# Which engine issues the later stack loads of an attention, and where in its order

## The diff under test

The stack loads of pairs 2 to 7 are issued by the sync engine: those of pair 2 behind the maxima of group 0 and ahead of the store of the last expert's rows, those of pairs 3 to 7 behind the maxima of groups 1, 3, 5, 7 and 9. Pairs 0 and 1 stay with GpSimd. Each pair has a semaphore of its own. GpSimd's own issues of pairs 2 to 7 are gone.

```diff
--- before.py
+++ after.py
@@ -255,8 +255,10 @@
         s_y, s_yT, s_yb, s_yr, d_y = sem("s_y"), sem("s_yT"), sem("s_yb"), sem("s_yr"), sem("d_y")
         d_gather = [sem(f"d_gather{b}") for b in range(B)]
         s_wy, s_comb = sem("s_wy"), sem("s_comb")
-        d_stack = [sem(f"d_stack{n}") for n in range(4)]
+        d_stack = [sem(f"d_stack{n}") for n in range(2)]
         d_ones = [sem("d_ones0"), sem("d_ones1")]
+        d_later = [sem(f"d_later{n}") for n in range(2, PAIRS)]
+        FIRST_PAIRS = 2
         s_vz, s_vslot = sem("s_vz"), sem("s_vslot")
         s_smax, s_red, s_mhi, s_msplit = sem("s_smax"), sem("s_red"), sem("s_mhi"), sem("s_msplit")
         s_mT, s_mev = sem("s_mT"), sem("s_mev")
@@ -356,6 +358,21 @@
             for kt in range(KT):
                 eng.dma_start(rows[kt * REST:(kt + 1) * REST, 2, 0:P],
                               xd_d[bass.ds(e * CAP + WHOLE, REST), kt * P:(kt + 1) * P]).then_inc(rows_sem(e), 16)
+
+        def stack_sem(p):
+            return d_stack[p] if p < FIRST_PAIRS else d_later[p - FIRST_PAIRS]
+
+        def load_stack(eng, p, sides=(0, 1)):
+
+            b = p // 2
+            for which in sides:
+                for r, part in enumerate((Q_TERMS, K_TERMS)[which]):
+                    src = parts_d[b, which, part][p % 2 * P:(p % 2 + 1) * P, :].rearrange(
+                        "(h m c) s -> h c m s", h=2, c=HD)
+                    for half in range(2):
+                        lo = half * HALF_ROWS
+                        dst = stack[lo + r:lo + MAX_ROW:NTERM, b % 2, which, p % 2 * HG:(p % 2 + 1) * HG, :]
+                        eng.dma_start(dst.bitcast(F32), src[half]).then_inc(stack_sem(p), 16)
 
         LOADS_W, LOADS_SMALL = 4, 1
         STACK_LOADS = 4 * NTERM
@@ -426,9 +443,20 @@
                         sp.dma_start(dst.bitcast(F32), mrow[at:at + 2 * TB, g % 2, :].bitcast(F32)).then_inc(d_mrow[g % 2], 16)
 
             load_max(0)
+            wait_used(sp, 3, E - 1)
+            for n in range(4, RING):
+                sp.wait_ge(d_parts[n], 16)
+            load_stack(sp, 2)
             store_rows(E - 1)
             for g in range(1, GROUPS):
                 load_max(g)
+                if g % 2 and 3 <= g // 2 + 3 < PAIRS:
+                    p = g // 2 + 3
+                    if p > 3:
+                        sp.wait_ge(s_exp, 16 * (p - 3))
+                        for n in range(4 * (p // 2 % 2), 4 * (p // 2 % 2) + 4):
+                            sp.wait_ge(d_parts[n], 32)
+                    load_stack(sp, p)
                 if g % GPB == 3 and g > GPB:
                     b = g // GPB - 1
                     sp.wait_ge(s_acc, 4 * b + 4)
@@ -493,18 +521,6 @@
             split_low(2, 0)
             split_low(3, 0)
 
-            def load_stack(p, sides=(0, 1)):
-
-                b = p // 2
-                for which in sides:
-                    for r, part in enumerate((Q_TERMS, K_TERMS)[which]):
-                        src = parts_d[b, which, part][p % 2 * P:(p % 2 + 1) * P, :].rearrange(
-                            "(h m c) s -> h c m s", h=2, c=HD)
-                        for half in range(2):
-                            lo = half * HALF_ROWS
-                            dst = stack[lo + r:lo + MAX_ROW:NTERM, b % 2, which, p % 2 * HG:(p % 2 + 1) * HG, :]
-                            pool.dma_start(dst.bitcast(F32), src[half]).then_inc(d_stack[p % 4], 16)
-
             def load_ones(b):
 
                 for half in range(2):
@@ -571,11 +587,11 @@
                 expert(e)
                 if e in (1, 2):
                     pool.wait_ge(s_y, 1)
-                    load_stack(0, (e - 1,))
+                    load_stack(pool, 0, (e - 1,))
                 if e == 2:
                     load_ones(0)
                 if e in (4, 5):
-                    load_stack(1, (e - 4,))
+                    load_stack(pool, 1, (e - 4,))
                 if e == 2:
                     pool.memset(vslot[:, 0, :, :, HD:HD + 1], 1.0).then_inc(s_vz, 1)
                     pool.memset(vslot[:, 1, :, :, 0:1], 1.0).then_inc(s_vz, 1)
@@ -617,7 +633,6 @@
             wait_used(pool, 3, E - 1)
             for n in range(4, RING):
                 pool.wait_ge(d_parts[n], 16)
-            load_stack(2)
             load_ones(1)
             for g in range(GROUPS):
                 p, u = divmod(g, 2)
@@ -630,12 +645,6 @@
                     context_low(p - 1)
                 if g in GATHER_AT:
                     gather(GATHER_AT.index(g))
-                if u == 0 and 3 <= p + 2 < PAIRS:
-                    if p > 1:
-                        pool.wait_ge(s_exp, 16 * (p - 1))
-                        for n in range(4 * ((p + 2) // 2 % 2), 4 * ((p + 2) // 2 % 2) + 4):
-                            pool.wait_ge(d_parts[n], 32)
-                    load_stack(p + 2)
                 if u == 1:
                     normalise(g - 1)
                 if g in COMBINE_AT:
@@ -1291,7 +1300,7 @@
             def first_max(n, e):
 
                 if n == 0:
-                    pe.wait_ge(d_stack[0], 16 * STACK_LOADS)
+                    pe.wait_ge(stack_sem(0), 16 * STACK_LOADS)
                 if n > 1:
                     pe.wait_ge(s_red, n - 1)
                 if n % 2:
@@ -1448,7 +1457,7 @@
             for g in range(MAXED):
                 p, u = divmod(g, 2)
                 if u == 0 and p + 1 < PAIRS:
-                    pe.wait_ge(d_stack[(p + 1) % 4], 16 * STACK_LOADS * ((p + 1) // 4 + 1))
+                    pe.wait_ge(stack_sem(p + 1), 16 * STACK_LOADS)
                 if g == 0:
                     pe.wait_ge(d_ones[0], 32)
                 if g == GPB:
```

## The program it belongs to

```python
xn = _layernorm(x)
qkv = (xn @ Wqkv_w.T + Wqkv_b).reshape(b, s, 3, 16, 16)
q, k, v = qkv[:, :, 0], qkv[:, :, 1], qkv[:, :, 2]
scores = einsum('bthd,bshd->bhts', q, k) / sqrt(16)
attn = softmax(scores, axis=-1)
ctx = einsum('bhts,bshd->bthd', attn, v).reshape(b, s, d)
attention = ctx @ out_w.T + out_b
# experts: top-1 of 8, capacity 320 rows each
dispatch = einsum('tec,th->ech', sec_mask_f, tokens)
h = gelu(einsum('ech,ehi->eci', dispatch, wi))
ans = einsum('tec,ech->th', combine_weights, einsum('eci,eih->ech', h, wo))
return x + attention + ans
```

## The kernel as it stood

| what | value |
|---|---|
| median of 3 runs | 368.13 us (366.86 to 368.53) |
| profiled execution, its own time | 366.49 us |
| its span in the profile | 364.7 us |
| TensorE busy | 350.4 us (96%) |
| VectorE busy | 274.2 us (75%) |
| ScalarE busy | 251.1 us (69%) |
| GpSimd busy | 201.0 us (55%) |
| stack loads issued by GpSimd | 96, 48.9 us busy, 3.6 us to landing |

### Its profile

How to read it: one execution, slowest core, us unless ns; L and a number is a source line. 1 busy time by engine, 2 the same in 40 slices (tenths; PEclk the granted TensorE clock), 3 DMA queues, 4 the chain that set the end, 5 groups by cost and what they waited for, 6 DMA issues and landing times.

```text
span 364.7 us, 6698 instructions
## 1 busy us (share of the span) xinstructions
PE 350.4 (96%) x2515; PEld 237.4 (65%) x2515; DVE 274.2 (75%) x382; ACT 251.1 (69%) x344; POOL 201.0 (55%) x281
## 2 busy tenths in 40 slices
PE   7999998999999999999989999999999999999895
PEld 7879777999999989899953333443444344444233
DVE  3996664644738686856579999999999999999424
ACT  1656764765856556575746787887878978787890
POOL 3104747174383335443253467896888859868530
PEclk9999999999999999999999999999999999999999
DMA  7479978997877467752134233072622518010011
GB/s 244 136 281 322 343 250 281 393 323 259 230 228 210 151 202 197 246 143 79 39 92 129 59 95 84 10 168 61 152 84 70 126 42 212 24 53 11 1 61 58
DMA packets 37052, 56.03 MB, mean 154 GB/s; under 512 B 4238, under 2 KB 23964, under 8 KB 37020
## 3 DMA queue, kind: packets, MB, share of 16 engines
q1 hardware_dynamic: 28528, 34.54, 28.5%
q0 software_dynamic: 7264, 19.87, 20.3%
q10 hardware_dynamic: 1228, 1.19, 1.0%
HBM read 37.37 MB, written 17.83 MB: 151 GB/s over the span
## 4 chain that ended last, share of the span: by engine, by line
PE 81%; DVE 8%; ACT 3%; issue 2%; DMA 2%; POOL 2%; ACTq 0%; SPq 0%; DVEq 0%; POOLq 0%
PE ps L1132 15%; PE ps L1419 14%; PE ps L1134 13%; PE ps L1133 13%; PE ps L1287 10%; PE ps L1401 10%; PE ps L1127 4%; DVE negm L1006 3%; ACT probs L817 2%; DMA acc<-in_L_attn_hidden_states 2%; PE ps L1436 1%; DVE stats L848 1%; POOL acc L603 1%; DVE xT_l L890 1%; DMA xd_even<-slots_scratch 1%
## 5 line engine op out<-in xcount | busy, mean ns | idle before, releaser
L1006 DVE TENSOR_REDUCE negm<-ps 128x2 f32<-128x1024 f32 x128 | 150.0, 1212 | 11.4 <-PE ps L1287 9.9
L817 ACT ACTIVATE probs<-ps 128x1024 f32<-128x1024 f32 x128 | 127.2, 1023 | 30.8 <-PE ps L1401 29.4
L469 POOL TENSOR_TENSOR wo_l<-raw_wo,wo_h 128x1024 fp32r<-128x1024 f32 x16 | 38.4, 2406 | 64.5 <-ACT wo_h L695 64.5
L1419 PE MATMUL ps<-probs,vslot 128*32 128x512 f32 (+1 forms) x584 | 66.7, 528 | 0.3 <-ACT probs L817 0.3
L1287 PE MATMUL ps<-stack 48*128 48x512 f32 x256 | 56.9, 451 | 1.8 <-DVE negm L1006 1.3
L1401 PE MATMUL ps<-stack 50*128 50x512 f32 x256 | 58.2, 461 | 0.4 <-ACT probs L817 0.2
L1032 DVE TENSOR_TENSOR hidden<-g,hidden 128x640 fp32r<-128x640 f32 x28 | 29.4, 1052 | 38.1 <-ACT hidden L772 37.8
L1401 PEld LDWEIGHTS ps<-stack 50*128 50x128 f32 x256 | 23.3, 183 | 42.5 <-DVE negm L1006 20.8
L506 POOL DMA_DIRECT2D stack<-parts_scratch x96 | 48.9, 525 | 0.4 <-PE ps L1134 0.4
L1287 PEld LDWEIGHTS ps<-stack 48*128 48x128 f32 x256 | 23.5, 184 | 27.8 <-ACT probs L817 17.1
L1132 PE MATMUL ps<-xdT_h,wi_h 128*128 128x320 f32 x128 | 40.1, 314 | 0.8 <-DVE xdT_l L953 0.8
(11 more groups left out here) (174 smaller groups left out, 624.3 us busy)
## 6 DMA issues: line engine op xcount, KB each, us to landing
stack<-parts_scratch POOLq DMA_DIRECT2D x96, 128.0 KB, 3.6
raw_wi<-in_L_ffn_wi SPq DMA_DIRECT2D x16, 512.0 KB, 4.6
raw_wo<-in_L_ffn_wo SPq DMA_DIRECT2D x16, 512.0 KB, 4.9
parts_scratch<-parts SPq DMA_DIRECT2D x16, 512.0 KB, 6.5
slots_scratch<-zeros POOLq DMA_DIRECT2D x1, 2560.0 KB, 10.1
acc<-in_L_attn_hidden_states SPq DMA_DIRECT2D x4, 512.0 KB, 5.4
expert_rows_scratch<-y_rows SPq DMA_DIRECT2D x8, 256.0 KB, 2.2
out<-acc SPq DMA_DIRECT2D x3, 512.0 KB, 3.0
```

The source lines that it names most:

```text
L469: pool.tensor_tensor(piece(k, wi_l, wo_l), piece(k, raw_wi, raw_wo), piece(k, wi_h, wo_h).bitcast(F32), ALU.subtract).then_inc(w_lo[k], 1)
L817: act.activation(probs[:, st, HP * pr:HP * pr + HP, :], ps[:, 2 * slot:2 * slot + 2, :], ACT.Exp, scale=SCALE).then_inc(s_exp, 1)
L1006: dve.tensor_reduce(negm[:, g % 2, c:HG * TB:8], ps[:, slot:slot + 2, :], AX_X, ALU.max, negate=True).then_inc(s_red, 1)
L1419: last = pe.matmul(ps[32 * j:32 * j + 32, 6, col], vslot[:, u, st, j, :], probs[:, st, HP * pr + side, col], start=(st == 0), stop=(st == ...
```

## Expected

The prediction took TensorE to bound the attention from about 220 us on. It added 1.4 us for TensorE's stall to 368.1 us, giving 369.5 us, 8 times in 10 between 367.3 and 371.5.

## Measured

Run time went up by 1.8%.

The kernel became slower: 373.84 us in the median of 6 executions (373.56 to 374.85) against 367.57 us of the kernel before (366.55 to 368.53). The ratio on record is 1.0179, with a 95% interval from 1.0155 to 1.0203; the quotient of the two medians is 1.0171. The profiled executions have spans of 371.8 us after and 364.7 us before, 7.1 us apart.

What follows compares the result with a forecast made beforehand.

Steps and rivals of the forecast that it cites:

- The place and the mechanism of the wait: Start of the attention: pair 2's loads delay the maxima rows of group 1, landing near 200.1 us, so TensorE stalls.
- TensorE bounds the rest: From about 220 us on, TensorE bounds the attention, busy for all 20.00 us of a 20 us stretch.
- the issuing taken from GpSimd is worth nothing: In the attention, about 6 us of GpSimd per pair is removed, with nothing expected from it in the end.
- the later loads have time to spare: Behind group 1, pair 3 adds little, and later loads have a whole group of spare time.
- six stack loads that GpSimd loses: In the attention, GpSimd loses its issuing of six stack loads and is not on the bounding path.
- The way to a faster time that the prediction named: Sync issues take about 0.5 us, group 1's maxima land in time, GpSimd's last combination comes forward: 367.2 us; faster by over 0.5%: 0.12.
- the length of the wait: Before the scores of group 1, TensorE stalls for about 1.9 us, or 1 to 1.5 us with shorter issues.
- the issue of a stack load at the 0.64 us of a maxima row: On the sync engine, 0.64 us per stack issue, about 7.6 us for pair 2's twelve, up to 194.3 us.
- From issue to landing: For the maxima rows of group 1, some 2.2 us, as for the store of rows on the same engine.
- The slack of 2.6 us: Before: last maxima row of group 1 landed near 195.6 us, TensorE began its scores at 198.16; this slack is used up.
- round 1.9 down to 1.4: The stall before group 1's scores, about 1.9 us, or 1 to 1.5 with shorter issues, entered the sum as 1.4 us.
- 368.1: Starting time in us for the whole kernel, to which the prediction added 1.4 us.

## Review

### Why the prediction was wrong

**The main cause.** The forecast was 369.5 us, 1.4 more than before; measured were 373.84 us, above the given range of 367.3 to 371.5. The twelve stack loads of pair 2 were put in the sync engine's order ahead of the store of the last expert's rows and of four small loads, the maxima rows of group 1, which TensorE needs next. The engine took 9.80 us to issue them, so the maxima rows of group 1 were issued 6.63 us later (198.08 instead of 191.45 us). TensorE waited 3.73 us for them, its clock fell from 2.4 to 1.2 GHz about 2 us into the wait and stayed there for about 10 us, and that cost another 3.3 us. With only pair 2's loads in that place the kernel took 374.6 us, as slow as the whole change; with all of the change's loads on the sync engine but pair 2 behind those maxima it took 368.37 us, and 366.4 to 367.0 us in executions at full clock, against 366.65 us of the kernel before.

**What was right.** The place and the mechanism of the wait: the prediction named the maxima rows of group 1 behind pair 2's loads, and the trace has the wait there. That TensorE bounds the rest, and that the issuing taken from GpSimd is worth nothing: it lost 36.9 us of busy time, and with pairs 3 to 7 alone on the sync engine, and 30.9 us less for GpSimd, the kernel took 367.39 us, a ratio of 1.0004 (0.9982 to 1.0026). That the later loads have time to spare held but for a small collision in that kernel, a wait of 0.35 us. The prediction speaks of six stack loads that GpSimd loses; it loses those of six pairs, 72 loads. The way to a faster time that the prediction named, issues of 0.5 us on the sync engine and an earlier last combination, did not come: the last combination still stands behind a wait for VectorE, and moved with everything else (from 333.14 to 340.22 us).

**The step that was mis-sized: the length of the wait.** The prediction had 1.9 us and used 1.4; it was 3.73. It took the issue of a stack load at the 0.64 us of a maxima row, 7.6 us for twelve. Elsewhere in the attention that holds (7.62 us for pair 3, 7.64 us for pair 2 in its later place), but here twelve took 9.80 us, where GpSimd had taken 6.04 for the same batch. The chain of waits after shows where three of them were longer (L375 is a stack load; the last line is the way of the last maxima row of group 1 to TensorE):

```profile
187.09 0.59 SPq L375
187.72 1.14 SPq L375
188.90 1.14 SPq L375
190.09 0.59 SPq L375
...
193.28 0.60 SPq L375
193.92 1.65 SPq L375
195.62 0.60 SPq L375
...
200.19 1.73 DMA stack<-mrow
```

Two of 1.14 us and one of 1.65 us make up the 2.2 us; with pair 2 alone on the sync engine three issues were long in the same places (1.09, 1.13 and 1.69 us). Longer batches are not bound to this place: pair 7's took 8.42 us, pair 3's took 8.43 with pairs 3 to 7 alone on the sync engine, and pair 2's took 8.66 with the wait filled. What the long issues waited for no row says, and no run tried it. From issue to landing the prediction assumed 2.2 us, taken from the store of rows; the last maxima row took 1.73, so that erred a little to the other side. The slack of 2.6 us that it gave the rows in the kernel before is not shown, as TensorE never waited for them there. To round 1.9 down to 1.4 for issues that might be shorter was a hedge to the wrong side.

**The step that was missing: the clock.** The sum had no term for what the idle stretch does to TensorE. The trace shows it: clock 1.00 up to 200 us, 0.57 in the stretch of the wait from 200 to 202, 0.50 up to 210, 0.74 in the next microsecond and 1.00 behind it. The half clock held for about 8.5 us of work behind the wait, and the matmuls in it took up to twice their time where TensorE is the bound, so the lag grew from 3.8 to 7.1 us. In a kernel with the wait filled by 60 products that nobody uses the clock stayed at 1.00 behind it, and the kernel took 370.32 us in the median of its executions at full clock. The section "What's actually happening" of the page "TensorE: Matmul & The Clock Gate" of the Trainium skill says that "the default state is throttled, and activity releases the throttle", with the two levels 1.2 and 2.4 GHz. With that the trace agrees: half clock 2 us into the idle stretch, full clock again behind 8.5 us of work.

**The sum again.** 366.65 us (the kernel before at full clock) and 3.7 for the wait and 3.3 for the clock make 373.7; measured were 373.84. The two medians are only 6.3 us apart (367.57 and 373.84), as the median before lies between its quicker and its slower executions, 366.55 to 368.53 us. The forecast started from 368.1, a median of three, which brought it nearer to the result than its loss of 1.4 us was. With the wait alone it would have been 370.3, inside the range that was given. The range was too narrow above, because it held only errors of the issue time and nothing that a wait sets off behind it.

### What to carry to other kernels

An engine that issues DMAs is a queue: before a batch is moved to it, list what stands behind the batch, and ask when each of these is needed, not only when the batch itself is needed. Here the loads of pair 2 are needed only by group 2, and put behind the four small transfers for group 1 they cost nothing that these runs can show. A wait of TensorE of some microseconds in a stage that it bounds can be priced twice, once as the wait and once as the matmuls at half clock behind it; here these were 3.7 and 3.3 us. A wait of 0.35 us in the same place, with pairs 3 to 7 alone on the sync engine, left the clock at 1.00.

### What the runs showed of the hardware

- The same kind of load took GpSimd 0.51 us to issue (6.17 us for twelve) and the sync engine 0.63 us (7.62 us for twelve), and 0.82 in the worst batch (9.80 us); the batch in that same place took GpSimd 0.50 (6.04 us). The section "SWDGE vs HWDGE vs iDMA" of the page "DMA: Bandwidth & Descriptors" of the Trainium skill calls the path of the sync engine the one of "faster setup". Of the issuing time this case's traces show the opposite.
- The landing time of a small load was not fixed: from its issue on the last maxima row of group 1 took 1.73 us in the change, and 5.03 us with pairs 3 to 7 alone on the sync engine, where GpSimd had issued twelve stack loads just before it and the sync engine issued twelve more right behind it. With GpSimd's loads alone (the kernel before), and with the sync engine's alone behind the rows (pair 2 put behind them), TensorE did not wait for these rows. How the two together delay them is not shown.
- TensorE's clock fell about 2 us into an idle stretch of 3.7 us in the change, and only 0.3 us behind the end of an equally long one with pair 2 alone on the sync engine; the half clock lasted until 8.5 and 7.1 us behind the end of the wait.
- The kernel before took 368.49 us instead of 366.65 in 7 of 20 executions, with a mean clock of 0.995, and none of these was profiled. The one execution at 0.995 that was, with the wait filled, has a spell at half clock from about 192.5 to 196 us, in the first group of the attention; from 190 to 192 us TensorE was busy for 1.29 of 2.00 us. The kernel before, at full clock, had 1.58 of 2.00 there. What sets the spell off is not shown.
